# Selective scan: decay factors in PSUM, projections on one pair of banks

**Trace summary.** The page is one execution under the profiler, slowest core; times in us unless marked ns, Lnnn a source line. Parts: engine busy times, 40 slices in busy tenths (PEclk is TensorE's granted clock), DMA queues, the critical chain, the costliest instruction groups (busy, mean ns, idle before and its releaser), DMA issues. The chain is left out here.

```text
span 3050.5 us, 39224 instructions; the slowest of 8 cores (3003.4 to 3050.5 us)
## 1 busy us (share of the span) xinstructions
PE 2618.3 (86%) x13371; PEld 1415.5 (46%) x13409; DVE 2225.0 (73%) x3734; ACT 1492.4 (49%) x2659; POOL 975.3 (32%) x707
## 2 busy tenths in 40 slices
PE   5989957777676668899988789999999999987998
PEld 4767722222222224677756434344444444433676
DVE  6667667999999996666647668778878877545443
ACT  4878734344444434344450225556656666534553
POOL 2132225666666672455564520000000000011442
PEclk9999977787888789999989969999999999876787
DMA  3000001111111110000000151001001000024541
GB/s 98 2 2 2 2 22 65 47 50 47 56 42 56 42 42 1 1 1 1 1 8 1 21 146 35 4 6 50 4 13 43 5 3 5 26 86 141 150 142 46
DMA packets 55577, 115.43 MB, mean 38 GB/s; under 512 B 10364, under 2 KB 38372, under 8 KB 49700
## 3 DMA queue, kind: packets, MB, share of 16 engines
q1 hardware_dynamic: 54660, 102.24, 11.1%
q0 software_dynamic: 720, 10.68, 0.9%
HBM read 86.49 MB, written 23.00 MB: 36 GB/s over the span
## 5 line engine op out<-in xcount | busy, mean ns | idle before, releaser
L829 DVE TENSOR_REDUCE l3s_part_max<-l3s_max_ps 128x1 f32<-128x512 f32 (+3 forms) x1152 | 685.3, 641 | 243.5 <-PE l3s_max_ps L723 146.4
L813 ACT ACTIVATE l3s_weights<-l3s_exp_ps 128x1024 f32<-128x1024 f32 (+1 forms) x576 | 518.4, 952 | 440.8 <-PE l3s_exp_ps L695 290.5
L2551 POOL TENSOR_TENSOR ss_drive<-ss_dx,ss_b_row 128x1024 f32<-128x1024 f32 x128 | 400.6, 3131 | 238.3 <-DVE ss_h L2601 238.2
L2601 DVE TENSOR_TENSOR_SCAN ss_h<-ss_decay,ss_state,ss_drive 128x512 f32<-128x512 f32 x256 | 438.8, 1744 | 0.2
L2506 ACT ACTIVATE ss_decay<-ss_delta,mb_a 128x512 f32<-128x512 f32 x256 | 183.6, 721 | 349.5 <-DVE ss_h L2601 349.5
L2442 PE MATMUL ss_y_ps<-ss_hc,ident 128*128 128x512 f32 x512 | 307.3, 732 | 21.8 <-DVE ss_y L2616 20.1
L746 PE MATMUL l3s_out_ps<-l3s_weights,l_v_all 128*32 128x512 f32 (+3 forms) x2304 | 300.8, 584 | 0.0
L601 POOL TENSOR_TENSOR l_part<-l_q,l_k 128x512 f32<-128x512 f32 x8 | 10.6, 1322 | 904.9 <-DMA l_k<-l_ctx 904.9
L2413 PE MATMUL ss_c_ps<-mb_dbl,mb_pick 104*128 104x512 f32 x128 | 88.4, 692 | 185.2 <-DVE ss_hc L2609 185.1
L1063 POOL TENSOR_TENSOR l2s_low<-l2s_full,l2s_high 128x512 fp32r<-128x512 f32 (+2 forms) x144 | 171.8, 1195 | 183.3 <-ACT l2s_high L1036 166.8
L723 PE MATMUL l3s_max_ps<-l_k,l_q 48*128 48x512 f32 (+3 forms) x576 | 168.8, 503 | 32.4 <-DMA l_k<-l_part 22.1
(11 more groups left out here) (379 smaller groups left out, 5034.7 us busy)
## 6 DMA issues: line engine op xcount, KB each, us to landing
ss_b_row<-ss_rows_dram SPq DMA_DIRECT2D x32, 1024.0 KB, 4.9
stu_toep_raw<-stu_spectra SPq DMA_DIRECT2D x128, 136.0 KB, 3.0
l_qk<-l_part POOLq DMA_DIRECT2D x4, 2048.0 KB, 15.3
stu_u_freq<-ot_u_hat SPq DMA_DIRECT2D x32, 256.0 KB, 4.1
lf_u<-stu_u_freq SPq DMA_DIRECT2D x32, 256.0 KB, 3.1
l_ctx<-l3s_out SPq DMA_DIRECT2D x128, 34.0 KB
l_part<-l_qk SPq DMA_DIRECT2D x32, 128.0 KB
na_raw<-L_raw SPq DMA_DIRECT2D x2, 1232.0 KB
```

Source lines behind the costliest of these rows:

```text
L813: act.activation(weights[:, e % PW_RING, :, q0:CH], exp_ps[:, e % E_RING, :, q0:CH], ACT.Exp, scale=scale)\
L829: dve.tensor_reduce(part_max[:, u, t, ck:ck + 1], max_ps[:, g % M_RING, 0:width], AX, ALU.max).then_inc(reduced, 1)
L2551: pool.tensor_tensor(drive[:, g % U_RING, :, :], dx[:, c % 2, :, :], row, ALU.mult).then_inc(S["driven"], 1)
L2601: dve.tensor_tensor_scan(h[:, g % H_RING, half, :], decay[:, s % A_RING, :], drive[:, g % U_RING, half, :], state[:, g % NST, half:half + ...
```

**Timings so far.**

- time, median of 3 runs: 3039.01 us (3035.06 to 3053.77)
- the profiled execution: 3052.08 us, span 3050.5 us on the slowest core
- spans of the eight cores: 3003.4 to 3050.5 us
- whole span, busy: PE 2618.3, DVE 2225.0, ACT 1492.4, POOL 975.3 us
- the scan, first to last `ss_h`: 487.9 to 1154.5 us
- 488 to 1160 us (672 us), busy: DVE 669.44, PE 466.23, POOL 418.02, ACT 270.12 us
- 488 to 1160 us, granted TensorE clock: 0.80

**Computes.**

```python
xn = (xs - mu) * lax.rsqrt(var + 1e-05) * norm_w + norm_b
xz = jnp.einsum('blc,ec->ble', xn, in_proj_w)
xin, z = jnp.split(xz, 2, axis=-1)
xp = jnp.pad(xin, ((0, 0), (d_conv - 1, 0), (0, 0)))
xc = conv_b + sum((xp[:, k:k + L, :] * conv_w[:, k] for k in range(d_conv)))
xc = jax.nn.silu(xc)
dbl = jnp.einsum('bld,ed->ble', xc, x_proj_w)      # dt (8), B (16), C (16)
delta = jax.nn.softplus(jnp.einsum('blr,dr->bld', dt, dt_proj_w) + dt_proj_b)
A = -jnp.exp(A_log)
dA = jnp.exp(delta[..., None] * A)                 # decay factors
dBu = delta[..., None] * B_ssm[:, :, None, :] * xc[..., None]

def step(h, inp):
    dA_t, dBu_t, C_t = inp
    h = dA_t * h + dBu_t
    y = jnp.einsum('bdn,bn->bd', h, C_t)
    return (h, y)
_, ys = lax.scan(step, h0, ...)
y = ys.transpose(1, 0, 2) + xc * D
y = y * jax.nn.silu(z)
out = jnp.einsum('bld,cd->blc', y, out_proj_w)
```

**Patch.** The decay factors move from a ring of four buffers in SBUF to a ring of three PSUM banks. To make room, the pair of banks for x and z and the pair for dt, rows and output become one pair, and the rows of C get one bank where they had two. The waits on TensorE and the slots in which the pieces of the projections are done are changed to fit the shared pair; ScalarE takes the output of a chunk one chunk later. No operation is added or left out.

```diff
-A_RING, U_RING, H_RING, HC_RING, C_RING, B_RING, B_GROUP = 4, 4, 4, 3, 2, 2, 4
+A_RING, U_RING, H_RING, HC_RING, C_RING, B_RING, B_GROUP = 3, 4, 4, 3, 1, 2, 4
 X_RING = 3
-TAIL_AT = 10
-
-
-AT = {"rows": 0, "copy_rows": 8, "low_rows": 9, "dt": 8, "mag": (18, 17), "em": 19, "log": 22,
-      "round_off": 18, "log_error": 19, "add_error": 20, "make_delta": 23, "dx": 15,
-      "x": (9, 13), "x_read": (23, 25), "make_x": 24, "z": (22, 23), "z_read": (30, 31), "make_gate": 30}
+KEEP_LAG = 2
+TAIL_AT = (25, 26, 27)
+TAKE_AT = 2
+
+
+AT = {"rows": 0, "copy_rows": 8, "low_rows": 6, "dt": 6, "mag": (15, 14), "em": 16, "log": 19,
+      "round_off": 15, "log_error": 16, "add_error": 17, "make_delta": 20, "dx": 15,
+      "x": (11, 15), "x_read": (21, 25), "make_x": 24, "z": (19, 21), "z_read": (26, 28), "make_gate": 26}
@@ selective_scan
-        decay = m.sb("ss_decay", [P, A_RING, CH])
-        xz_ps, dt_ps = m.ps("ss_xz_ps", [P, NHF, CH]), m.ps("ss_dt_ps", [P, NHF, CH])
+        work_ps, decay = m.ps("ss_work_ps", [P, NHF, CH]), m.ps("ss_decay", [P, A_RING, CH])
+        xz_ps = dt_ps = work_ps
@@ tensor: project_x
                     if n == 0 and tap == TAP:
-                        need(pe, "z_made", c)
+                        need(pe, "relued", NHF * c)
@@ tensor: project_z
-                    if n == 0:
-                        pe.wait_ge(S["x_read"], NHF * (c + 1))
+                    pe.wait_ge(S["x_read"], NHF * c + n + 1)
@@ tensor: project_rows
-                need(pe, "relued", NHF * c)
+                pe.wait_ge(S["z_made"], c + 1)
@@ tensor: tail
                 if part == 0:
+                    need(pe, "z_made", min(c + 4, CPI))
                     need(pe, "relued", NHF * min(c + 3, CPI))
@@ tensor: loop over states
-                    in_gap(stage_a, stage_b, c, 2 * n)
-                    in_gap(stage_a, stage_b, c, 2 * n + 1)
-                    if c and 0 <= n - TAIL_AT <= NHF:
-                        tail(c - 1, n - TAIL_AT)
+                    for slot in (2 * n, 2 * n + 1):
+                        in_gap(stage_a, stage_b, c, slot)
+                        if c and slot in TAIL_AT:
+                            tail(c - 1, TAIL_AT.index(slot))
@@ scalar: loop over states
-            KEEP_LAG = A_RING // NHF
@@
-                    if c and n == NST - 1:
-                        tail(c - 1)
+                        if c >= 2 and 2 * n + half == TAKE_AT:
+                            tail(c - 2)
@@
+            tail(CPI - 2)
             tail(CPI - 1)
```

**After the run.** Run time went down by 3.9%.

The changed kernel takes 2923.18 us (median of 10 runs), against 3039.5 us before on the same chip: 0.9613 times the time, 95% interval 0.9577 to 0.9649, which is 117.6 us less. That is faster, as forecast, but by 29 us more than forecast. In some executions the cores of one die run at a lower clock whatever the kernel is; the ratio leaves them out.

The account below looks back on a forecast made before the run. VectorE was taken to set the scan stage's pace. Shorter scans save 113 us, new waits cost about 24 us, leaving 89 us: 3039 - 89 = 2950 us, range 2922 to 2990 us.

Parts of the forecast that it names:

- VectorE bounds the stage: In the scan stage, only shortening VectorE's work can shorten the stage, until another engine takes over; its scans wait 0.2 us in all.
- the scan would have one length: On VectorE, with decay factors in PSUM, every scan takes about 1.27 us, where the mean was 1744 ns.
- the cost of the new layout: Shared bank pair, single C bank and ring of three: 2 to 3 us of waits per chunk, about 24 us in all.
- The single C bank: C row's 692 ns matmul starts only after VectorE weighs the state before; two 1.27 us scans cover it, barring the exceptions.
- the case that the prediction named: Exception to the scans covering the C row's matmul: TensorE is busy with projections, or its clock is low.
- the saving: VectorE's scan time: 438.8 - 256 x 1.272 = 113 us removed by moving decay factors to PSUM.
- The other side: Single C bank and shared pair make TensorE delay each of 128 states 1.1 us, about 3065 us; slower by over 1%: 0.03.

**Why the prediction was right in its mechanism and too small in its sum.**

**What the change does, and the main cause of its gain.** Before, each scan read the decay factors and the drive from SBUF while GpSimd's product read SBUF as well, and whichever started first kept the other out until its end: all 108 long scans of 256 started while a product ran and ended 1.08 to 1.09 us after it. With the decay factors in PSUM the longest of 256 scans fell from 3378 to 1278 ns, VectorE's time in scans from 438.8 to 315.2 us, and the kernel to 0.9613 times its time (0.9577 to 0.9649). With only the decay factors put back into SBUF the kernel took 1.0003 times the time of before (0.9967 to 1.0040), with a stage of 661.9 us where the changed one has 546.8. With the old layout and GpSimd's product cut to half its columns the stage took 547.0 us. So the main cause is the mutual wait of the scan and GpSimd's product, and its removal by the place of one operand. The Trainium skill, SBUF — State Buffer, section "Who interferes with whom", says that a VectorE instruction with two SBUF inputs contends with a GpSimd instruction that reads SBUF, and "Issue order, not op shape, decides who blocks". The runs agree: with only one half's factors in SBUF, the scan that starts ahead of the product keeps its 1257 ns in the median and makes the product 3141 ns instead of 2428, and in the places where the product started first the scan took 3.37 us.

**Right: VectorE bounds the stage and the scan would have one length.** The prediction read, from another instruction with one SBUF tensor, an SBUF column and a PSUM operand that was never held (715 to 747 ns), that the scan would always take about 1.27 us. It takes 1264 ns in the mean. The reading was sound: seven of the sixteen executions it rested on had started while a product was already running (one at 582.86 us, its product at 582.37) and still took 0.73 us.

**Wrong: the cost of the new layout, charged at twice what it was.** The prediction charged 2 to 3 us of new waits in each of eight chunks and a few at the front, about 24 us, and called it an estimate. VectorE's idle time in the stage grew from 0.5 to 7.6 us, and the first scan starts 4.8 us later: 12 us. The largest new wait is 5.7 us for ScalarE's copies of the rows, spread over seven chunks; with the decay factors put back into SBUF and all else as changed it is 5.2 us, so it belongs to the new layout. The single C bank, of which the prediction spoke first, cost one wait of 1.1 us, where the matmul of the row stood behind 2.25 us of projections: the case that the prediction named, TensorE busy with projections, came once in 128 states. With the C matmul doubled in every state the stage took 546.9 us, against 546.8. The prediction counted that matmul at its mean of before, 692 ns. In the changed kernel it takes 563 ns in the mean: TensorE's granted clock in the stage, over the eight cores, is 0.86 to 0.91 where it was 0.73 to 0.82, while its wait for the weighing went from 185.1 to 124.1 us.

**Wrong: the saving, by 11 us, by a slip in the reading.** The prediction subtracted 256 times the median duration (325.6 us) from the group's busy time (438.8 us), and got 113. The busy time counts overlap once, and the scans overlap: two in a row show 2.45 us, not 2.54. The same column after says 315.2, so the saving was 123.6 us. Mean against median on one side and the other would have said 256 x (1744 - 1272) ns = 121 us.

**Missed: the wait was mutual, and other instructions share in it.** The product took 3250 ns in the median before and 2358 after, so GpSimd was held as well. The prediction said that a VectorE instruction with all operands in SBUF stands still until GpSimd is done. That is so only if the product started first. A subtraction and an addition on VectorE, all in SBUF, took 1194 ns and were not held before, and now take 2180 and 2416 ns, while a third instruction went from 2776 to 663 ns and a fourth from 3190 to 2538. Together these came to -3.9 us, so the slip had no price here. The third reads only one tensor, from SBUF, and two constants; before, each of its seven executions in the stage took 2.77 to 2.78 us and ended 0.55 us after a product that had started ahead of it. So a single SBUF input does not by itself keep an instruction clear of GpSimd.

**The other side.** The way to a slower kernel, TensorE holding every state back by 1.1 us, did not come about; with one matmul more in each state, 51.4 us of TensorE's time in all, the stage was no longer than without it.

**The sum.** The prediction: 113 - 24 = 89 us, 2950 us, and a range that began at 2922 us. The trace: 126.9 us less of VectorE's work (123.6 of it in the scans) and 7.2 us more of idle time, 119.7 us in the stage, less 4.8 us at its front, 115 us at the end of the scan. Both terms of the sum were off to the same side, the saving too small and the cost too large. The ratio gives 117.6 us, about 2921 us from 3039. The 3 us between the two lie within the interval.

**What to carry to other kernels.**

Where VectorE is saturated and the same instruction has two durations, lay its long executions beside GpSimd's: if they end about one execution after a GpSimd instruction, the loss is a wait. Here, moving one of the scan's two SBUF operands to PSUM removed it for both engines (123.6 us of VectorE's time and 90.0 us of GpSimd's). Size it by one column on both sides, busy time against busy time or mean against mean. And count the price of tighter buffers from the slack at the place, here two scans of 1.27 us over a matmul of 0.5, and from what else stands in that engine's queue, not by a flat charge for each chunk.

**What the runs showed of the hardware that was not expected.**

A loss that comes mostly from the pair: decay factors of one half in SBUF cost 37.6 us or 14.6 us, of both halves 115.1 us. With half 0 alone it is mostly the product that is held (3141 ns in the mean), and GpSimd has time to spare. With half 1 alone the product is not held (2428 ns) and is all but over when the scan of half 1 starts (1308 ns in the median). With both, the scan of half 0 delays the product by 0.9 us, and just that delay pushes the product's end into the scan of half 1.

ScalarE's exponential into PSUM takes 692 ns, into SBUF 721 ns, seen side by side in one kernel (the one with half 1 in SBUF). ScalarE waits for VectorE in this stage, so that is worth nothing here.
